# Eight-core decoder block, quantised stage: which engine scales and rounds, row maxima of the context by multiply-and-maximum, another order of the integer turns

## The chip, the cores and the metric

One Trainium2 chip, one program on its 8 cores. A batch row goes to two cores; each works on all 512 tokens of its row up to the second quantised product and then finishes its own 256 tokens. The cores do not talk to each other. The metric is device microseconds (us) of the slowest core. TensorE multiplies and turns (transposes), VectorE, ScalarE and GpSimd do the rest; in the profile they are PE (and PEld for its weight loads), DVE, ACT and POOL.

## The reference, cut to what matters

Three stages follow each other: two layers of retention attention with a GELU network, a quantised expert, and a gated MLP with a router. The change lies in the expert. It is this function, called twice, with `w` the 512 x 512 input and then the 512 x 256 context `ctx`:

```
def _smooth_quant_linear(x, w):
    s = max(sqrt(max(amax(|x|, axis=0), EPS) / max(amax(|w|, axis=0), EPS)), EPS)
    xs, ws = x / s, w * s
    x_scale = max(amax(|xs|, axis=-1), EPS) / 127
    w_scale = max(amax(|ws|, axis=-1), EPS) / 127
    x_q = clip(round(xs / x_scale), -127, 127)
    w_q = clip(round(ws / w_scale), -127, 127)
    return x_q @ w_q.T * x_scale * w_scale.T

gate, up = split(_smooth_quant_linear(norm(x), w), 2)
y = _smooth_quant_linear(silu(gate) * up, ctx)
```

## The kernel before

The text below calls the two calls the first and the second product. In both, column maxima are taken with the columns on the partitions and row maxima with the rows on the partitions, so that TensorE turns every matrix there and back. TensorE also runs `keep_running` products that nobody reads, to fill its idle time.

**First product.** The normalised x lies turned in four PSUM banks (`QUANT_BANKS`, one for each 128 columns). VectorE makes S and 1/S from the maxima (L1397, L1399; GpSimd takes the root, L1693). Then four things run beside each other:

- x is multiplied by 1/S into `q_sT`: columns 0 and 1 by ScalarE (L988), 2 and 3 by VectorE (L1417). TensorE turns them back into `BACK_BANKS` (L638).
- GpSimd multiplies the turned w by S, four times 128x512 (L1712); TensorE turns it back into `W_BACK_BANKS` (L645, L650).
- TensorE spreads S over all partitions into bank 2 (L633). VectorE takes the row maxima of w from |w| (made earlier, L983) times that row: one multiply-and-maximum instruction for each 128 rows (L1421). So it needs no turned w.
- VectorE takes the row maxima of x from the banks (L1426), and makes the scale and its reciprocal of each side (`row_scales`, L1404 and L1406).

Rounding adds and subtracts 1.5 * 2^23. ScalarE adds for w (L996) and for rows 0 to 2 of x (L1000); VectorE adds for row 3 of x (L1429). GpSimd subtracts for w rows 0 to 2 (L1716) and x rows 0 and 1 (L1719); VectorE for w row 3 (L1432), x row 3 (L1434) and x row 2 (L1439). The integers are turned (L660, L675) and clipped by VectorE (w L1437, x L1446). Between the two clips stand four tiny VectorE instructions (L1440 to L1443, 128x2) that prepare the second product, and behind them a fifth (L1448). GpSimd then adds the two halves of the residual into `X2` (128x1024, L1723); that add waits for VectorE's last subtraction (`qx_int` at 2). The product is L685.

**Second product.** VectorE dequantises (L1454, L1458), ScalarE applies Silu (L1006), the result is turned, maxima and S follow as before. ScalarE multiplies the activations by 1/S (L1017), VectorE the turned ctx by S (L1478). Both are turned (L705, L711). VectorE takes row maxima of both from the banks (L1480, L1484). ScalarE rounds x and two row blocks of ctx (L1020, L1024), VectorE the other two (L1490); VectorE subtracts (L1487, L1494). TensorE turns x's integers (L719), spreads ctx's scales (L624), turns ctx's integers (L728); VectorE clips (L1496, L1498). The product is L736.

Each engine runs its own list in order, and the lists are written out by hand: `quant_first` and `quant_second` stand once for each of TensorE, ScalarE and VectorE, and GpSimd's part stands at the end of its list. Semaphores are counted waits, for instance

```
pool.wait_ge(s["qx_int"], 2)
pool.tensor_tensor(X2[:, :, :], X2[:, :, :], q_sT[:, HT:TT, :], ALU.add)
```

Weights for the MLP were loaded by SyncE's queue long before; the change touches no DMA.

Of the kernel before, what the change touches and what calls it, by code (L numbers as in the profile page):

```python
# [5 lines left out]
P = 128  # L6
# [68 lines left out]
def decoder_kernel(nc, x, wa_attn, wb_attn, wa_ffn, wb_ffn, params, b2, consts, decay,  # L75
# [6 lines left out]
    with ExitStack() as ctx:  # L82
# [230 lines left out]
        def _(pe):  # L313
# [313 lines left out]
            def quant_first():  # L627

                pe.wait_ge(s["f_added"], HT * pairs_before(LAYERS * NI))
                keep_running(bank[2], 12)  # L630
                pe.wait_ge(s["qs_s"], 1)
                for k in range(KT):
                    mm = pe.matmul(bank[2][:, k * P:(k + 1) * P], qs[:, S_, k:k + 1].to_broadcast([P, P]), ident[:, :], start=True, stop=True)  # L633
                mm.then_inc(s["qs_row"], 1)
                for k in (0, 2, 1, 3):
                    pe.wait_ge(s["qx_scaled_dve" if k >= 2 else "qx_scaled"], k % 2 + 1)
                    for t in range(TT):
                        mm = pe.transpose(bank[BACK_BANKS[t]][:, k * P:(k + 1) * P], q_sT[:, k, t * P:(t + 1) * P], ident[:, :])  # L638
                        if k == KT - 1:
                            mm.then_inc(s["qx_back"], 1)  # L640

                for k in range(KT):
                    pe.wait_ge(s["qw_scaled"], k + 1)
                    for t in range(TT - 1):
                        mm = pe.transpose(bank[W_BACK_BANKS[t]][:, k * P:(k + 1) * P], wT[:, k, t * P:(t + 1) * P], ident[:, :])  # L645
                        if k == KT - 1:
                            mm.then_inc(s["qw_back"], 1)
                pe.wait_ge(s["qw_rowmax"], TT)
                for k in range(KT):
                    mm = pe.transpose(bank[W_BACK_BANKS[-1]][:, k * P:(k + 1) * P], wT[:, k, (TT - 1) * P:TT * P], ident[:, :])  # L650
                mm.then_inc(s["qw_back"], 1)

                pe.wait_ge(s["qw_round"], 1)
                keep_running(bank[W_BACK_BANKS[0]], 4)
                pe.wait_ge(s["qw_round"], 2)
                for t in range(TT):
                    pe.wait_ge(*((s["qw_int_pool"], t + 1) if t < 3 else (s["qw_int"], 1)))
                    for k in range(KT):
                        at_ = k % 2 * SEQ + t * P
                        mm = pe.transpose(bank[W_BACK_BANKS[k // 2]].bitcast(bf16)[:, at_:at_ + P], q_wint[:, t, k * P:(k + 1) * P], identb[:, :])  # L660
                        if t == TT - 1 and k % 2:
                            mm.then_inc(s["qw_iturned"], 1)
                    if t < TT - 1:
                        pe.wait_ge(s["qw_round"], 3)
                        keep_running(bank[5], 2)

                scale_row(bank[5], range(QI // P))

                pe.wait_ge(s["qx_round"], 2)
                keep_running(bank[BACK_BANKS[0]], 2)  # L670
                for t in (0, 1, 3, 2):
                    pe.wait_ge(*((s["qx_int_pool"], t + 1) if t < 2 else (s["qx_int"], 4 - t)))
                    for k in range(KT):
                        at_ = k % 2 * SEQ + t * P
                        mm = pe.transpose(bank[BACK_BANKS[k // 2]].bitcast(bf16)[:, at_:at_ + P], q_xint[:, t, k * P:(k + 1) * P], identb[:, :])  # L675
                        if t == 2 and k % 2:
                            mm.then_inc(s["qx_turned"], 1)

                keep_running(bank[7], 5)
                pe.wait_ge(s["qx_clip"], 2)  # L680
                pe.wait_ge(s["qw_clip"], 2)
                pe.wait_ge(s["qr_copied"], 1)
                for t in range(TT):
                    for k in range(KT):
                        mm = pe.matmul(bank[2 + t][:, :], q_xT[:, k, t * P:(t + 1) * P], q_wT[:, k, :],  # L685
                                       start=k == 0, stop=k == KT - 1)
                    mm.then_inc(s["q_out"], 1)

            def quant_second():
# [11 lines left out]
                keep_running(bank[7], 10)  # L701
                for k in range(K):
                    pe.wait_ge(s["qx_scaled"], 2 + k + 1)
                    for t in range(HT):
                        mm = pe.transpose(bank[2][:, t * QI + k * P:t * QI + (k + 1) * P], q_sT[:, k, t * P:(t + 1) * P], ident[:, :])  # L705
# [10 lines left out]
                pe.wait_ge(s["qx_int"], 3)  # L716
# [107 lines left out]
        def _(act):  # L824
# [124 lines left out]
            def ffn_item(l, i):  # L949
# [25 lines left out]
                if last and i in (3, 4, 5):  # L975
                    for j in range(2):
                        act.wait_ge(s["qw_turned"], 2 * (i - 3) + j + 1)
                        dst = ctxT[:, j, :] if i == 5 else wT[:, 2 * (i - 3) + j, :]
                        act.activation(dst, bank[4 + j][:, :], ACT.Copy).then_inc(s["qw_copied"], 1)
                if last and i in (5, 6):  # L980
# [4 lines left out]
            def quant_first():  # L985
                act.wait_ge(s["qs_rs"], 1)
                for k in range(2):
# [11 lines left out]
                for t in range(TT - 1):  # L999
# [8 lines left out]
            def quant_second():  # L1008
# [5 lines left out]
                act.wait_ge(s["qs_rs"], 2)  # L1014
                for k in range(K):
                    act.wait_ge(s["q_picked"], k + 1)
                    act.activation(q_sT[:, k, 0:HALF], q_sT[:, k, 0:HALF], ACT.Copy, scale=qs[:, RS, k:k + 1]).then_inc(s["qx_scaled"], 1)  # L1017
                act.wait_ge(s["qx_recip"], 2)
                for t in range(HT):
                    act.activation(q_x[:, t, 0:QI], bank[2][:, t * QI:(t + 1) * QI], ACT.Identity, scale=qs[:, XR, t:t + 1],  # L1020
                                   bias=magic[:, 0:1]).then_inc(s["qx_round"], 1)
                act.wait_ge(s["qw_recip"], 2)
                for t in range(2):
                    act.activation(qw_rows[2][:, t, :], bank[3][:, t * QI:(t + 1) * QI], ACT.Identity,  # L1024
# [41 lines left out]
        def _(dve):  # L1066
# [334 lines left out]
            def row_scales(st, side, n, most, scale, recip):  # L1401
                name = "qx_max" if side == "qx" else "qw_rowmax"
                dve.wait_ge(s[name], {1: TT, 2: TT + (1 if side == "qx" else 2)}[st])
# [4 lines left out]
            def quant_first():  # L1408
# [6 lines left out]
                dve.wait_ge(s["qs_rs"], 1)  # L1415
                for k in range(2, KT):
                    dve.tensor_scalar(q_sT[:, k, :], bank[QUANT_BANKS[k]][:, :], qs[:, RS, k:k + 1], None, ALU.mult).then_inc(s["qx_scaled_dve"], 1)  # L1417
# [6 lines left out]
                for t in range(TT):  # L1424
# [4 lines left out]
                dve.tensor_scalar(q_x[:, TT - 1, :], bank[BACK_BANKS[-1]][:, :], qs[:, XR, TT - 1:TT], MAGIC,  # L1429
                                  ALU.mult, ALU.add).then_inc(s["q_round_dve"], 1)  # L1430
                dve.wait_ge(s["qw_round"], TT)
                dve.tensor_scalar(q_wint[:, TT - 1, :], qw_rows[1][:, TT - 1, :], MAGIC, None, ALU.subtract).then_inc(s["qw_int"], 1)  # L1432
                dve.wait_ge(s["q_round_dve"], 1)
                dve.tensor_scalar(q_xint[:, TT - 1, :], q_x[:, TT - 1, :], MAGIC, None, ALU.subtract).then_inc(s["qx_int"], 1)  # L1434
# [3 lines left out]
                dve.wait_ge(s["qx_round"], TT - 1)  # L1438
                dve.tensor_scalar(q_xint[:, TT - 2, :], q_x[:, TT - 2, :], MAGIC, None, ALU.subtract).then_inc(s["qx_int"], 1)  # L1439
# [4 lines left out]
                for kp in range(2):  # L1444
                    dve.wait_ge(s["qx_turned"], kp + 1)
                    dve.tensor_scalar(q_xT[:, 2 * kp:2 * kp + 2, :], tiles(bank[BACK_BANKS[kp]].bitcast(bf16)[:, :], 2), QMAX, -QMAX, ALU.min, ALU.max).then_inc(s["qx_clip"], 1)  # L1446
# [14 lines left out]
            def quant_second():  # L1461
# [14 lines left out]
                smoothing(2)  # L1476
                for k in range(K):
                    dve.tensor_scalar(ctxT[:, k, :], ctxT[:, k, :], qs[:, S_, k:k + 1], None, ALU.mult).then_inc(s["qw_scaled"], 1)  # L1478
                dve.wait_ge(s["qx_back"], TT + 1)
                dve.tensor_reduce(qs[:, XM, 0:HT], tiles(bank[2][:, :], HT), AX.X, ALU.max, apply_absolute_value=True).then_inc(s["qx_max"], 1)  # L1480
                row_scales(2, "qx", HT, XM, XS, XR)
                for j in range(2):
                    dve.wait_ge(s["qw_back"], TT + j + 1)
                    dve.tensor_reduce(qs[:, WM, 2 * j:2 * j + 2], tiles(bank[3 + j][:, :], 2), AX.X, ALU.max, apply_absolute_value=True).then_inc(s["qw_rowmax"], 1)  # L1484
                row_scales(2, "qw", TT, WM, WS, WR)
                dve.wait_ge(s["qx_round"], TT - 1 + HT)
                dve.tensor_scalar(q_xint[:, 0:HT, 0:QI], q_x[:, 0:HT, 0:QI], MAGIC, None, ALU.subtract).then_inc(s["qx_int"], 1)  # L1487
                dve.wait_ge(s["qw_recip"], 2)
                for t in range(2, TT):
                    dve.tensor_scalar(qw_rows[2][:, t, :], bank[4][:, t % 2 * QI:(t % 2 + 1) * QI], qs[:, WR, t:t + 1], MAGIC,  # L1490
                                      ALU.mult, ALU.add).then_inc(s["q_round_dve"], 1)
                for j in range(2):
                    dve.wait_ge(*((s["q_round_dve"], 3) if j else (s["qw_round"], TT + 2)))
# [109 lines left out]
        def _(pool):  # L1603
# [113 lines left out]
            for t in range(2):  # L1717
# [4 lines left out]
            pool.wait_ge(s["qx_int"], 2)  # L1722
# [79 lines left out]
```

## Time and profile before

| | us |
|---|---|
| three runs | 525.38, 527.64, 528.77 (median 527.64) |
| the profiled execution | 528.93 |
| its span on the slowest core (core 1) | 527.1 |
| spans of the other seven cores | 522.0 to 524.6 |
| PE, DVE, ACT, POOL busy in the span | 500.5, 363.5, 207.8, 240.6 |

Rows below are of core 1. A windows row has the stretch, its length, the busy time (and instructions) of PE, PEld, DVE, ACT and POOL, the granted TensorE clock as a share of full speed, the DMA share and GB/s. In a timeline row the columns are start, duration, engine, line, operation, output and inputs, shapes, count, and in brackets the idle time before it with what ended it. Equal neighbours on an engine are merged, and the duration of a row with xN runs from the first start to the last end; durations overlap the next start a little. PE rows are modelled at their ends.

### The profile page before, as it was taken

The page shows a single profiled execution, that of the slowest core. Times are in us where ns is not written, and L with a number is a line of the kernel's source. Part 1 is how long each engine was busy: PE and PEld are TensorE (multiplying, and loading weights), DVE is VectorE, ACT ScalarE, POOL GpSimd, SP SyncE. Part 2 cuts the span into 40 slices and gives each one's busy share as a digit, 9 for nine tenths or more (in the row PEclk, how much of TensorE's full clock was granted, in tenths as well). Part 3 has the DMA queues.
Part 4 walks back from the last instruction along what each step waited for, and adds up shares of the span by engine and source line. Part 5 has one row for each costly group of instructions (what it writes and reads, how often), then busy time and mean ns, then how long its engine had stood idle before and what let it go on. Part 6 is the DMA issues. An engine that isn't in the chain of part 4 may idle for free.

```text
span 527.1 us, 8820 instructions; the slowest of 8 cores (522.0 to 527.1 us)
## 1 busy us (share of the span) xinstructions
PE 500.5 (95%) x3520; PEld 442.7 (84%) x3520; DVE 363.5 (69%) x578; ACT 207.8 (39%) x395; POOL 240.6 (46%) x178
## 2 busy tenths in 40 slices
PE   6799999999999999999999899999999889999997
PEld 2598999888999988989999899999986446999996
DVE  5847666769656265767666786587587984698883
ACT  2344545473433123454545644144431631343220
POOL 1512763583463264226725742642554601565750
PEclk9889999999999999999999999999999999899999
DMA  8502302424222020022006283212023000243611
GB/s 221 207 1 101 101 1 64 176 82 160 81 81 99 21 80 1 1 77 103 24 0 240 87 304 131 80 58 103 1 81 119 1 1 1 75 161 126 240 41 40
DMA packets 10344, 47.07 MB, mean 89 GB/s; under 512 B 1728, under 2 KB 2112, under 8 KB 5952
## 3 DMA queue, kind: packets, MB, share of 16 engines
q1 hardware_dynamic: 10016, 46.42, 24.7%
q8 instruction: 28, 0.46, 0.4%
q10 hardware_dynamic: 288, 0.09, 0.1%
q14 instruction: 12, 0.10, 0.1%
HBM read 45.99 MB, written 0.52 MB: 88 GB/s over the span
## 4 chain that ended last, share of the span: by engine, by line
PE 70%; DVE 10%; POOL 7%; issue 7%; ACT 3%; DMA 2%; SPq 0%; POOLq 0%; ACTq 0%; DVEq 0%
PE bank L201 21%; PE bank L203 20%; PE bank L202 20%; PE bank L393 2%; PE bank L436 2%; DMA raw_in<-wa_attn_dram 2%; POOL ffn_hidden L1608 1%; POOL w_in L1637 1%; PE bank L420 1%; POOL w_in L1628 1%; POOL y_rstd L1612 1%; PE bank L380 1%; PE bank L443 1%; POOL rstd L1617 1%; POOL w_in L1608 1%
## 5 line engine op out<-in xcount | busy, mean ns | idle before, releaser
L201 PE MATMUL bank<-x_turned,w_in 128*128 128x256 f32 x528 | 152.6, 289 | 0.4 <-issue 0.4
L203 PE MATMUL bank<-x_turned,w_in 128*128 128x256 f32 x528 | 150.6, 285 | 0.0
L202 PE MATMUL bank<-x_turned,w_in 128*128 128x256 f32 x528 | 150.5, 285 | 0.0
L201 PEld LDWEIGHTS bank<-x_turned,w_in 128*128 128x128 f32 x528 | 102.2, 194 | 2.7 <-ACT x_turned L1049 0.9
L202 PEld LDWEIGHTS bank<-x_turned,w_in 128*128 128x128 f32 x528 | 102.4, 194 | 0.9
L1608 POOL TENSOR_TENSOR ffn_hidden<-hidden,one 128x512 fp32r<-128x512 f32 x41 | 49.8, 1217 | 115.1 <-ACT hidden L961 77.3
L203 PEld LDWEIGHTS bank<-x_turned,w_in 128*128 128x128 f32 x528 | 102.3, 194 | 0.0
L1075 DVE TENSOR_TENSOR ffn_hidden<-hidden,ffn_hidden 128x512 fp32r<-128x512 f32 x41 | 55.5, 1362 | 47.7 <-POOL ffn_hidden L1608 47.7
L201 PE MATMUL bank<-w_out,ffn_hidden 128*128 128x512 f32 x164 | 64.6, 394 | 0.0
L202 PE MATMUL bank<-w_out,ffn_hidden 128*128 128x512 f32 x164 | 64.1, 391 | 0.0
L203 PE MATMUL bank<-w_out,ffn_hidden 128*128 128x512 f32 x164 | 63.9, 390 | 0.0
L1637 POOL TENSOR_TENSOR w_in<-raw_in,w_in 128x1024 fp32r<-128x1024 f32 x24 | 62.5, 2603 | 1.9
L961 ACT ACTIVATE hidden<-bank,params 128x256 f32<-128x256 f32 x64 | 30.2, 474 | 71.3 <-PE bank L203 71.2
L1608 POOL TENSOR_TENSOR w_in<-raw_in,one 128x1024 fp32r<-128x1024 f32 x24 | 45.9, 1913 | 11.0 <-DMA raw_in<-wa_attn_dram 7.8
L1075 DVE TENSOR_TENSOR w_in<-raw_in,w_in 128x1024 fp32r<-128x1024 f32 x24 | 45.4, 1896 | 2.2 <-ACT w_in L841 1.7
L847 ACT ACTIVATE w_out<-raw_out 128x1024 fp32r<-128x1024 f32 (+2 forms) x25 | 30.0, 1201 | 32.3 <-PE bank L203 32.3
L201 PE MATMUL bank<-w_in,x_turned 128*128 128x256 f32 x128 | 37.7, 295 | 1.3 <-DVE x_turned L1075 1.1
L1075 DVE TENSOR_TENSOR w_out<-raw_out,w_out 128x1024 fp32r<-128x1024 f32 (+2 forms) x27 | 37.6, 1391 | 1.9 <-ACT w_out L847 1.8
L203 PEld LDWEIGHTS bank<-w_out,ffn_hidden 128*128 128x128 f32 x164 | 30.8, 188 | 6.6
L202 PE MATMUL bank<-w_in,x_turned 128*128 128x256 f32 x128 | 36.2, 282 | 0.0
L203 PE MATMUL bank<-w_in,x_turned 128*128 128x256 f32 x128 | 36.2, 282 | 0.0
L201 PEld LDWEIGHTS bank<-w_out,ffn_hidden 128*128 128x128 f32 x164 | 30.9, 188 | 6.0 <-issue 0.4
(231 smaller groups left out, 921.0 us busy)
## 6 DMA issues: line engine op xcount, KB each, us to landing
raw_in<-wa_mlp_dram SPq DMA_DIRECT2D x9, 1024.0 KB, 5.4
raw_in<-wa_attn_dram SPq DMA_DIRECT2D x8, 1024.0 KB, 5.1
raw_in<-wa_ffn_dram SPq DMA_DIRECT2D x8, 1024.0 KB, 7.5
raw_out<-wb_ffn_dram SPq DMA_DIRECT2D x8, 1024.0 KB, 5.3
raw_out<-wb_mlp_dram SPq DMA_DIRECT2D x9, 512.0 KB, 3.2
raw_out<-wb_attn_dram SPq DMA_DIRECT2D x8, 256.0 KB, 2.7
quant_area_attn<-quant_w_dram SPq DMA_DIRECT2D x1, 1024.0 KB, 7.5
quant_area_attn<-x_rows_dram SPq DMA_DIRECT2D x1, 1024.0 KB, 10.6
```

Of the source, the lines that this page charges most:

```text
L201: pe.matmul(out_, wh, vh, start=start, stop=False)
L202: pe.matmul(out_, wh, vl, start=False, stop=False)
L203: return pe.matmul(out_, wl, vh, start=False, stop=stop)
L380: mm = pe.matmul(bank[4][:, 0:4 * HEAD], kR[:, part, t, :], v, start=(t, part) == (0, 0), stop=(t, part) == (HT - 1, 1))
L393: mm = pe.matmul(bank[2 + r][:, j * HALF:HALF + j * P], kT[rows, n % 2, kp, keys], qT[rows, n % 2, qp, rest], start=(kp, qp) == (0, 0), st ...
L420: mm = pe.matmul(o[:, rest], vH[:, n % 2, t, r, :, :].rearrange("p s n -> p (s n)"), S_diag[:, r, 0, cols], start=t == 0 and h == 0, stop= ...
L436: mm = pe.matmul(bank[5][:, at_:at_ + HEAD], yT[:, r, t * P:(t + 1) * P], centre[:, :], start=True, stop=True)
L847: act.activation(WB[:, g % 2, 0, 0:n], rawB[:, g % 2, 0:n], ACT.Copy).then_inc(s["wb_hi"], 1)
L961: act.activation(hid[:, ft, :], bank[ft][:, 0:HALF], ACT.Gelu_apprx_tanh, bias=b1[:, l * CHUNKS + c, ft:ft + 1]).then_inc(s["f_gelu"], 1)
L1075: return dve.tensor_tensor(dst, full, f(hi), ALU.subtract)
L1608: return pool.tensor_tensor(hi, full, one[:, 0:1].to_broadcast([P, n]), ALU.mult)
L1637: pool.tensor_tensor(WA[:, g % 2, 1, 0:WSPLIT], rawA[:, g % 2, 0:WSPLIT], f(WA[:, g % 2, 0, 0:WSPLIT]), ALU.subtract).then_inc(s["wa_lo_fi ...
```

## The change

- ScalarE scales all four columns of x by 1/S (L988); VectorE's two scalings (L1417) are gone. TensorE turns them in the order 0, 1, 2, 3.
- VectorE adds the rounding constant for x rows 3 and 2 (L1429), ScalarE for rows 0 and 1. VectorE then subtracts for w row 3 and, right behind it, x rows 3, 2 and 1; GpSimd for x row 0 alone. `X2`'s add waits for `qx_int` at 3.
- TensorE turns x's integers in the order 3, 2, 1, 0, into the last two of `BACK_BANKS`, and fills bank 6 in place of bank 7.
- Second product: ScalarE takes |ctx| in the last GELU item, and multiplies the turned ctx by S; VectorE multiplies the activations by 1/S. TensorE spreads S into bank 5, and VectorE takes ctx's row maxima from |ctx| by the multiply-and-maximum instruction (four of 128x256), ahead of x's. VectorE rounds x, ScalarE all of ctx.

```
@@ TensorE quant_first
-                for k in (0, 2, 1, 3):
-                    pe.wait_ge(s["qx_scaled_dve" if k >= 2 else "qx_scaled"], k % 2 + 1)
+                for k in range(KT):
+                    pe.wait_ge(s["qx_scaled"], k + 1)
...
-                pe.wait_ge(s["qx_round"], 2)
+                pe.wait_ge(s["qx_round"], 1)
                 keep_running(bank[BACK_BANKS[0]], 2)
-                for t in (0, 1, 3, 2):
-                    pe.wait_ge(*((s["qx_int_pool"], t + 1) if t < 2 else (s["qx_int"], 4 - t)))
+                for t in (3, 2, 1, 0):
+                    pe.wait_ge(*((s["qx_int"], 4 - t) if t else (s["qx_int_pool"], 1)))
@@ TensorE quant_second
                 keep_running(bank[7], 10)
+                pe.wait_ge(s["qs_s"], 2)
                 for k in range(K):
-                    pe.wait_ge(s["qx_scaled"], 2 + k + 1)
+                    mm = pe.matmul(bank[5][:, k * P:(k + 1) * P], qs[:, S_, k:k + 1].to_broadcast([P, P]), ident[:, :], start=True, stop=True)
+                mm.then_inc(s["qs_row"], 1)
+                for k in range(K):
+                    pe.wait_ge(s["qx_scaled_dve"], k + 1)
...
@@ ScalarE ffn_item
+                if last and i == NI - 1:
+                    act.wait_ge(s["qw_turned"], 6)
+                    act.activation(qw_rows[2], qw_rows[2], ACT.Abs).then_inc(s["qw_abs"], 1)
@@ ScalarE quant_second
                 for k in range(K):
-                    act.wait_ge(s["q_picked"], k + 1)
-                    act.activation(q_sT[:, k, 0:HALF], q_sT[:, k, 0:HALF], ACT.Copy, scale=qs[:, RS, k:k + 1]).then_inc(s["qx_scaled"], 1)
...
+                    act.activation(ctxT[:, k, :], ctxT[:, k, :], ACT.Copy, scale=qs[:, S_, k:k + 1]).then_inc(s["qw_scaled"], 1)
@@ VectorE quant_first
-                dve.wait_ge(s["qs_rs"], 1)
-                for k in range(2, KT):
-                    dve.tensor_scalar(q_sT[:, k, :], bank[QUANT_BANKS[k]][:, :], qs[:, RS, k:k + 1], None, ALU.mult).then_inc(s["qx_scaled_dve"], 1)
...
-                dve.tensor_scalar(q_x[:, TT - 1, :], bank[BACK_BANKS[-1]][:, :], qs[:, XR, TT - 1:TT], MAGIC,
-                                  ALU.mult, ALU.add).then_inc(s["q_round_dve"], 1)
+                for t in (3, 2):
+                    dve.tensor_scalar(q_x[:, t, :], bank[BACK_BANKS[t]][:, :], qs[:, XR, t:t + 1], MAGIC,
+                                      ALU.mult, ALU.add).then_inc(s["q_round_dve"], 1)
                 dve.wait_ge(s["qw_round"], TT)
                 dve.tensor_scalar(q_wint[:, TT - 1, :], qw_rows[1][:, TT - 1, :], MAGIC, None, ALU.subtract).then_inc(s["qw_int"], 1)
-                dve.wait_ge(s["q_round_dve"], 1)
-                dve.tensor_scalar(q_xint[:, TT - 1, :], q_x[:, TT - 1, :], MAGIC, None, ALU.subtract).then_inc(s["qx_int"], 1)
+                for t in (3, 2, 1):
+                    dve.wait_ge(*((s["q_round_dve"], 4 - t) if t > 1 else (s["qx_round"], 2)))
+                    dve.tensor_scalar(q_xint[:, t, :], q_x[:, t, :], MAGIC, None, ALU.subtract).then_inc(s["qx_int"], 1)
...
-                dve.wait_ge(s["qx_round"], TT - 1)
-                dve.tensor_scalar(q_xint[:, TT - 2, :], q_x[:, TT - 2, :], MAGIC, None, ALU.subtract).then_inc(s["qx_int"], 1)
@@ VectorE quant_second
-                    dve.tensor_scalar(ctxT[:, k, :], ctxT[:, k, :], qs[:, S_, k:k + 1], None, ALU.mult).then_inc(s["qw_scaled"], 1)
+                    dve.tensor_scalar(q_sT[:, k, 0:HALF], q_sT[:, k, 0:HALF], qs[:, RS, k:k + 1], None, ALU.mult).then_inc(s["qx_scaled_dve"], 1)
+                for t in range(TT):
+                    dve.tensor_tensor_reduce(out=qw_rows[2][:, t, :], in0=qw_rows[2][:, t, :], in1=bank[5][:, 0:QI], scale=1.0, scalar=0.0,
+                                             op0=ALU.mult, op1=ALU.max, accum_out=qs[:, WM, t:t + 1]).then_inc(s["qw_rowmax"], 1)
+                row_scales(2, "qw", TT, WM, WS, WR)
...
@@ GpSimd
-            for t in range(2):
+            for t in range(1):
                 pool.wait_ge(s["qx_round"], t + 1)
...
-            pool.wait_ge(s["qx_int"], 2)
+            pool.wait_ge(s["qx_int"], 3)
             pool.tensor_tensor(X2[:, :, :], X2[:, :, :], q_sT[:, HT:TT, :], ALU.add).then_inc(s["x2_picked"], 1)
```

## Rows read from the trace of the kernel before

**Rows 1.** Windows: busy time of each engine in the first product and behind the stage

```profile
405.50:418.80 13.30, 11.87 (x94) 8.04 (x95) 12.95 (x33) 8.99 (x12) 10.94 (x10) 1.00 0.01 1
...
442.80:527.10 84.30, 81.09 (x564) 76.04 (x564) 59.39 (x45) 23.96 (x27) 41.40 (x23) 0.98 0.28 107
```

**Rows 2.** Chain of work that ended last: start, us, what

```profile
414.35 1.18 DVE quant_area_h L1434
```

**Rows 3.** Timeline of VectorE, first product

```profile
407.08 0.68 DVE L1421 CUSTOM_DVE_ANT_0 quant_area_attn<-quant_area_attn,bank 128x512 f32<-128x512 f32 x1
...
408.90 0.68 DVE L1421 CUSTOM_DVE_ANT_0 quant_area_attn<-quant_area_attn,bank 128x512 f32<-128x512 f32 x1
...
412.41 0.60 DVE L1404 TENSOR_SCALAR quant_scales<-quant_scales 128x4 f32<-128x4 f32 x1
...
413.26 0.75 DVE L1429 TENSOR_SCALAR quant_area_attn<-bank,quant_scales 128x512 f32<-128x512 f32 x1
...
414.26 1.26 DVE L1434 TENSOR_SCALAR quant_area_h<-quant_area_attn 128x512 bf16<-128x512 f32 x1
415.45 1.27 DVE L1437 TENSOR_SCALAR quant_area_h<-bank 128x1024 bf16<-128x1024 bf16 x2
416.64 0.41 DVE L1439 TENSOR_SCALAR quant_area_h<-quant_area_attn 128x512 bf16<-128x512 f32 x1
416.98 0.15 DVE L1440 TENSOR_TENSOR quant_scales<-quant_scales,own_half 128x2 f32<-128x2 f32 x1
...
417.19 0.13 DVE L1443 TENSOR_TENSOR quant_scales<-quant_scales 128x2 f32<-128x2 f32 x1
...
418.64 0.97 DVE L1448 TENSOR_SCALAR quant_scales<-quant_scales 128x2 f32<-128x2 f32 x1
```

**Rows 4.** Timeline of GpSimd, first product

```profile
405.58 4.03 POOL L1712 TENSOR_TENSOR quant_w_turned<-quant_w_turned,quant_scales 128x512 f32<-128x512 f32 x4 [0.28 <-DVE quant_scales L1397]
410.95 3.03 POOL L1716 TENSOR_TENSOR quant_area_h<-quant_area_attn,magic 128x512 bf16<-128x512 f32 x3 [1.34 <-ACT quant_area_attn L996]
414.12 2.30 POOL L1719 TENSOR_TENSOR quant_area_h<-quant_area_attn,magic 128x512 bf16<-128x512 f32 x2
417.23 2.36 POOL L1723 TENSOR_TENSOR x_affine<-x_affine,quant_area_xt 128x1024 f32<-128x1024 f32 x1 [0.81 <-DVE quant_area_h L1439]
```

**Rows 5.** Timelines of GpSimd and VectorE in the MLP behind the stage

```profile
452.55 2.70 POOL L1637 TENSOR_TENSOR w_in<-raw_in,w_in 128x1024 fp32r<-128x1024 f32 x1
...
453.41 1.86 DVE L1530 TENSOR_TENSOR router_work<-top 128x2 f32<-128x2 f32 x1
```

**Rows 6.** Timeline of ScalarE

```profile
393.32 1.06 ACT L847 ACTIVATE w_out<-raw_out 128x1024 fp32r<-128x1024 f32 x1 [6.12 <-PE bank L203]
...
405.75 1.26 ACT L988 ACTIVATE quant_area_xt<-bank,quant_scales 128x512 f32<-128x512 f32 x2 [10.21 <-DVE quant_scales L1399]
...
413.26 2.12 ACT L1000 ACTIVATE quant_area_attn<-bank,magic,quant_scales 128x512 f32<-128x512 f32 x3 [0.38 <-DVE quant_scales L1406]
```

**Rows 7.** Timeline of PE

```profile
405.56 1.16 PE L633 MATMUL bank<-ident,quant_scales 128*128 128x128 f32 x8 [0.28 <-DVE quant_scales L1397]
...
418.78 3.63 PE L685 MATMUL bank<-quant_area_h 128*128 128x512 bf16 x16 [0.19 <-DVE quant_area_h L1446]
...
431.41 0.40 PE L719 MATMUL bank<-ident_bf,quant_area_h 128*128 128x128 bf16 x4 [1.37 <-DVE quant_area_h L1487]
```

**Rows 8.** Timeline of VectorE, second product

```profile
426.79 0.86 DVE L1478 TENSOR_SCALAR quant_area_attn<-quant_area_attn,quant_scales 128x512 f32<-128x512 f32 x2
...
429.36 1.27 DVE L1484 TENSOR_REDUCE quant_scales<-bank 128x2 f32<-128x512 f32 x2
...
430.96 0.40 DVE L1487 TENSOR_SCALAR quant_area_h<-quant_area_attn 128x512 bf16<-128x512 f32 x1
431.27 0.87 DVE L1490 TENSOR_SCALAR quant_area_attn<-bank,quant_scales 128x256 f32<-128x256 f32 x2
```

**Rows 9.** Windows: the stretch behind the stage in which the granted clock is lowest

```profile
452.00:456.00 4.00, 4.00 (x24) 4.00 (x23) 3.93 (x6) 0.47 (x1) 3.17 (x2) 0.59 0.02 4
```

More of the change, by code:

```diff
@@ L667, in quant_first @@
                 scale_row(bank[5], range(QI // P))
-                pe.wait_ge(s["qx_round"], 2)
+                pe.wait_ge(s["qx_round"], 1)
                 keep_running(bank[BACK_BANKS[0]], 2)
-                for t in (0, 1, 3, 2):
-                    pe.wait_ge(*((s["qx_int_pool"], t + 1) if t < 2 else (s["qx_int"], 4 - t)))
+                for t in (3, 2, 1, 0):
+                    pe.wait_ge(*((s["qx_int"], 4 - t) if t else (s["qx_int_pool"], 1)))
                     for k in range(KT):
                         at_ = k % 2 * SEQ + t * P
-                        mm = pe.transpose(bank[BACK_BANKS[k // 2]].bitcast(bf16)[:, at_:at_ + P], q_xint[:, t, k * P:(k + 1) * P], identb[:, :])
-                        if t == 2 and k % 2:
+                        mm = pe.transpose(bank[BACK_BANKS[2 + k // 2]].bitcast(bf16)[:, at_:at_ + P], q_xint[:, t, k * P:(k + 1) * P], identb[:, :])
+                        if t == 0 and k % 2:
                             mm.then_inc(s["qx_turned"], 1)
-                keep_running(bank[7], 5)
+                keep_running(bank[6], 5)
                 pe.wait_ge(s["qx_clip"], 2)
@@ L715, in quant_second @@
                 keep_running(bank[7], 4)
-                pe.wait_ge(s["qx_int"], 3)
+                pe.wait_ge(s["qx_int"], 4)
                 for k in range(K):
@@ L986, in quant_first @@
                 act.wait_ge(s["qs_rs"], 1)
-                for k in range(2):
+                for k in range(KT):
                     act.activation(q_sT[:, k, :], bank[QUANT_BANKS[k]][:, :], ACT.Copy,
@@ L998, in quant_first @@
                 act.wait_ge(s["qx_recip"], 1)
-                for t in range(TT - 1):
+                for t in range(2):
                     act.activation(q_x[:, t, :], bank[BACK_BANKS[t]][:, :], ACT.Identity, scale=qs[:, XR, t:t + 1],
@@ L1013, in quant_second @@
                     act.activation(q_sT[:, k, 0:HALF], bank[0][:, half_cols(k)], ACT.Copy, scale=qs[:, UP, k:k + 1]).then_inc(s["q_first"], 1)
-                act.wait_ge(s["qs_rs"], 2)
+                act.wait_ge(s["qs_s"], 2)
                 for k in range(K):
-                    act.wait_ge(s["q_picked"], k + 1)
-                    act.activation(q_sT[:, k, 0:HALF], q_sT[:, k, 0:HALF], ACT.Copy, scale=qs[:, RS, k:k + 1]).then_inc(s["qx_scaled"], 1)
[L1018 to L1021, printed above, removed]
+                    act.activation(ctxT[:, k, :], ctxT[:, k, :], ACT.Copy, scale=qs[:, S_, k:k + 1]).then_inc(s["qw_scaled"], 1)
                 act.wait_ge(s["qw_recip"], 2)
-                for t in range(2):
-                    act.activation(qw_rows[2][:, t, :], bank[3][:, t * QI:(t + 1) * QI], ACT.Identity,
+                for t in range(TT):
+                    act.wait_ge(s["qw_back"], TT + t // 2 + 1)
+                    act.activation(qw_rows[2][:, t, :], bank[3 + t // 2][:, t % 2 * QI:(t % 2 + 1) * QI], ACT.Identity,
                                    scale=qs[:, WR, t:t + 1], bias=magic[:, 0:1]).then_inc(s["qw_round"], 1)
@@ L1402, in row_scales @@
                 name = "qx_max" if side == "qx" else "qw_rowmax"
-                dve.wait_ge(s[name], {1: TT, 2: TT + (1 if side == "qx" else 2)}[st])
+                dve.wait_ge(s[name], {1: TT, 2: TT + (1 if side == "qx" else TT)}[st])
                 dve.tensor_scalar(qs[:, scale, 0:n], qs[:, most, 0:n], QEPS, 1.0 / QMAX, ALU.max, ALU.mult).then_inc(s[side + "_scale"], 1)
@@ L1445, in quant_first @@
                     dve.wait_ge(s["qx_turned"], kp + 1)
-                    dve.tensor_scalar(q_xT[:, 2 * kp:2 * kp + 2, :], tiles(bank[BACK_BANKS[kp]].bitcast(bf16)[:, :], 2), QMAX, -QMAX, ALU.min, ALU.max).then_inc(s["qx_clip"], 1)
+                    dve.tensor_scalar(q_xT[:, 2 * kp:2 * kp + 2, :], tiles(bank[BACK_BANKS[2 + kp]].bitcast(bf16)[:, :], 2), QMAX, -QMAX, ALU.min, ALU.max).then_inc(s["qx_clip"], 1)
                 dve.wait_ge(s["qs_up_known"], 4)
@@ L1476, in quant_second @@
                 smoothing(2)
+                dve.wait_ge(s["qs_rs"], 2)
                 for k in range(K):
-                    dve.tensor_scalar(ctxT[:, k, :], ctxT[:, k, :], qs[:, S_, k:k + 1], None, ALU.mult).then_inc(s["qw_scaled"], 1)
+                    dve.wait_ge(s["q_picked"], k + 1)
+                    dve.tensor_scalar(q_sT[:, k, 0:HALF], q_sT[:, k, 0:HALF], qs[:, RS, k:k + 1], None, ALU.mult).then_inc(s["qx_scaled_dve"], 1)
+                dve.wait_ge(s["qs_row"], 2)
+                dve.wait_ge(s["qw_abs"], 3)
+                for t in range(TT):
+                    dve.tensor_tensor_reduce(out=qw_rows[2][:, t, :], in0=qw_rows[2][:, t, :], in1=bank[5][:, 0:QI], scale=1.0, scalar=0.0,
+                                             op0=ALU.mult, op1=ALU.max, accum_out=qs[:, WM, t:t + 1]).then_inc(s["qw_rowmax"], 1)
+                row_scales(2, "qw", TT, WM, WS, WR)
                 dve.wait_ge(s["qx_back"], TT + 1)
@@ L1481, in quant_second @@
                 row_scales(2, "qx", HT, XM, XS, XR)
-                for j in range(2):
[L1483 to L1493, printed above, removed]
+                dve.wait_ge(s["qx_recip"], 2)
+                for t in range(HT):
+                    dve.tensor_scalar(q_x[:, t, 0:QI], bank[2][:, t * QI:(t + 1) * QI], qs[:, XR, t:t + 1], MAGIC,
+                                      ALU.mult, ALU.add).then_inc(s["q_round_dve"], 1)
+                dve.wait_ge(s["q_round_dve"], 2 + HT)
+                dve.tensor_scalar(q_xint[:, 0:HT, 0:QI], q_x[:, 0:HT, 0:QI], MAGIC, None, ALU.subtract).then_inc(s["qx_int"], 1)
+                for j in range(2):
+                    dve.wait_ge(s["qw_round"], TT + 2 * (j + 1))
                     dve.tensor_scalar(q_wint[:, 2 * j:2 * j + 2, 0:QI], qw_rows[2][:, 2 * j:2 * j + 2, :], MAGIC, None, ALU.subtract).then_inc(s["qw_int"], 1)
@@ L1716, in _ @@
                 pool.tensor_tensor(q_wint[:, t, :], qw_rows[1][:, t, :], magic[:, 0:1].to_broadcast([P, DIM]), ALU.subtract).then_inc(s["qw_int_pool"], 1)
-            for t in range(2):
+            for t in range(1):
                 pool.wait_ge(s["qx_round"], t + 1)
```

## The prediction

> **What bounds the kernel now.** I read the spans of the cores first, then the busy times by stage, then the chain of waits inside the stage that is changed, then the timelines of the four engines there. The stage behind the quantised one is bound by TensorE, busy 81.1 of 84.3 us [rows 1], so whatever the quantised stage loses or gains passes to the end of the kernel nearly whole. In the first product VectorE is the engine to watch: busy 12.95 of 13.30 us [rows 1]. "Busy" holds stalls too. The chain gives 1.18 us to L1434 [rows 2], a subtraction of 128x512. The same form at L1439 takes 0.41 [rows 3]. The difference has a pattern: L1434 ends at 415.52, and GpSimd's first L1719, which is half of a pair that began at 414.12 and lasted 2.30, ends about 415.25 [rows 4]. L1404, 128x4, takes 0.60, where L1440, 128x2, takes 0.15, and ends at 413.01, as the second of GpSimd's three L1716 does. L1448, 128x2, takes 0.97 and ends at 419.61; GpSimd's L1723 ends at 419.59. So certain VectorE instructions stand still until the running GpSimd instruction is over. L1437 (from a PSUM bank, 1.27 for two beside L1719) and L1421 (one operand in a bank, 0.68) do not. I therefore cost the change with GpSimd's timeline laid beside VectorE's.
>
> **First product, part by part.** Times are on core 1's clock, before against after.
>
> *Scaling.* Removed: L1417, two VectorE instructions, after which L1421 began at 407.08 [rows 3]. Now L1421 waits only for the S row, which TensorE ends at 406.72 [rows 7]: 0.3 us earlier. ScalarE issues four instead of two; two take 1.26 from 405.75 [rows 6], so four at most 2.52, to 408.27, and TensorE's last turn of x ends by 408.8. That is up to 0.4 later than with four shared out, but VectorE needs these banks only behind the w maxima at 409.8, and w's last turn waits for GpSimd's fourth scaling at 409.61 [rows 4] as before. Cost: nothing, and up to 0.4 if that cover were gone.
>
> *The 0.3 us that VectorE gains is lost again.* Four L1421 step by 0.61 (407.08 to 408.90 in three steps [rows 3]), so L1404 for w would start at 409.3, inside GpSimd's fourth scaling, and be released at 409.61: a gain of 0.1. The x maxima end at 412.2, and the next L1404 is asked for at 412.3 and released by GpSimd's second L1716, again near 412.9. The reciprocal of x's scale lands 0.1 earlier at best, at 413.15.
>
> *Rounding and subtracting.* VectorE now issues two L1429. The row began at 413.26, and the instruction behind it at 413.93, so 0.67 each: from 413.2 to 414.5. Then come four subtractions in a row. GpSimd has one of x's left, started when ScalarE's first L1000 lands (0.71 each of three in 2.12 [rows 6]), so from about 414.05, and 1.01 long (a third of L1716's 3.03 [rows 4]), until 415.05. The first subtraction is held from 414.5 to 415.05 and ends at 415.35; three more step by 0.34 (416.64 to 416.98 [rows 3]). At 416.3 VectorE starts the w clips, two in 1.2, where it started them at 415.45 before. So at 417.5 it stands where it stood at 416.64 plus the 0.34 of L1439, at 416.98: 0.5 us late. What hides behind this: GpSimd, with one subtraction less, is free from 415.05.
>
> *The moved wait of GpSimd's add.* This is the term that counts. Before, `X2`'s add waited for L1439, the last VectorE work ahead of L1440; the add began at 417.23, and L1443, the last of the tiny four, at 417.19 [rows 3, 4]. They slipped in ahead of it by 0.04 us. After, the third subtraction of x ends at 416.36, before both clips, so the add starts at about 416.54 and lasts 2.36, to 418.9. L1440 is asked for at 417.5. It is a TENSOR_TENSOR with both inputs in SBUF, and the trace of before has no L1440 beside an add. Nearest rows: L1530, the same operation on 128x2, took 1.86 and ended at 455.27 with GpSimd's L1637 at 455.25 [rows 5]; L1448 was held by this very add. From both sides: held not at all, 0; held to the end, 1.4. I take 1.4, by L1530. Behind it on VectorE's list stand L1441 to L1443 (0.28 in all) and the x clips (1.27, as L1437), and TensorE's product waits for those. 418.9 + 0.28 + 1.27 = 420.45, so L685 starts at 420.5 instead of 418.78 [rows 7]: **+1.7 us**. With no hold of the four it would be 419.1, +0.3; with no hold at all, 418.6, -0.2.
>
> The Trainium skill bears on it ("SBUF — State Buffer", Who interferes with whom): a VectorE instruction with two SBUF inputs contends with a GpSimd instruction that reads SBUF, whichever is first keeps the shared pair of ports for its whole length, and one with a single SBUF input outside the two-port modes is free. By that rule L1440 is held and a reciprocal would not be, which is +1.7; if only scalar instructions were held, +0.3. L1530 agrees with it.
>
> **Second product.** ScalarE's |ctx| is one 128x1024 instruction of about 1.06 ahead of L847, before which ScalarE sat idle 6.12 us [rows 6]: nothing; were that idle gone, 1.06. From 1/S on, VectorE did before: two L1478 (0.86), a wait for the turned activations, their maxima, ctx's maxima (1.27 for two, 0.64 each), scales behind either, then L1487 at 430.96 [rows 8]. A pair of scales costs 0.40: 0.25 from L1404's end at 413.01 to L1429 at 413.26, and 0.15 as L1440 [rows 3]. After: two scalings of 128x256 (0.15 to 0.47 each, between the 128x2 forms and a full L1478; I take 0.27, about half an L1478 with its start), four multiply-and-maximum of 128x256 (0.30 to 0.61 each; I take 0.34), scales, x maxima 0.64, scales, two roundings of x (0.87, as L1490), and the subtraction. The S row costs TensorE four of the eight pieces that took 1.16 [rows 7], 0.65 from S, which stands just ahead of L1478's start at 426.79, so it is ready at 427.4, when the scalings end. 427.45 + 4 x 0.34 + 0.40 + 0.64 + 0.40 + 0.87 = 431.1 for the subtraction, against 430.96, and some hundredths at each of three new waits: **+0.2 us**. ctx's integers come earlier, but TensorE turns them behind x's integers and the scale row, as before, so L719 at 431.41 [rows 7] moves to 431.6 and all behind it. Bounds: with the low ends -0.2, with the high ends +1.3; were ctx's side the late one in truth, -0.6.
>
> **Sum.** 1.7 + 0.2 = +1.9 us. The profiled execution took 528.93 (its span 527.1 and 1.83 around it), 1.29 above the median of the three runs, so 530.8 there; on the median of 527.64 it is 529.5, +0.36%. That is under 1%, about what a measurement of this kernel can tell from no change.
>
> **Rivals.**
>
> *The tiny four are not held.* Then +0.3 + 0.2 = +0.5, 528.1. For: before, no L1440 ever stood beside the add. Against: L1530. It decides if L1440 starts at once at 417.5.
>
> *Faster: VectorE's load decides.* The first product sheds two scalings (2 x 0.67) and takes on one rounding (0.67) and one subtraction (0.34), -0.3 on an engine that is 97% busy; the second product ends on ctx's side, -0.6. Together -0.9, 526.7. For: the busy share. Against: it needs both no hold and a TensorE that does not wait for x's integers in the second product; L719 waited 1.37 us for just those. It decides from the point where L685 starts before 418.78.
>
> *A lower clock behind the stage.* The granted clock averaged 0.59 of full speed in 452 to 456 us [rows 9], part of it at the lower of its two levels, after the thin TensorE work of the stage. The change leaves TensorE idle some 2 us before L685 (filling work ends near 418.4). One more such stretch costs 4 x 0.41 = 1.6 us: 531.1; two, 532.7. Against: the slowest core has its stretch already, and the clock stood at 1.00 all through the first product [rows 1].
>
> **How the numbers follow.** Forecast 0.53, not held 0.20, faster 0.12, clock 0.15. Predicted 529.5. The range takes in the faster case (526.7) and two lower stretches of the clock (532.7), and some of the spread of the three runs, 3.4 us: 526.3 to 533.0. Slower by over 1% (beyond 532.9) needs a second loss of the clock or the second product's high end on top: 0.06. Faster by over 1% (below 522.4) needs more than all of the faster case: 0.02. Within 1%: 0.92.
>
> **What would show it.** Right: a VectorE TENSOR_TENSOR of 128x2 of over 1 us that ends with GpSimd's `X2` add, and the first product's L685 some 1.7 us later after the S row than before; the first of the four subtractions longer than 0.8 us, the other three 0.42; in the second product, four short multiply-and-maximum instructions and L719 later after 1/S by 0.2 to 0.3. Wrong: the tiny four at 0.15 each; the add starting behind the clips; L685 at or before its old distance from the S row; in the second product, TensorE waiting for ctx's integers instead of x's.

## The result and the profile after

The changed kernel takes 530.74 us (median of 5; 529.81 to 531.34) against 527.64: ratio 1.0060, 95% interval [1.0035, 1.0085], so 1.8 to 4.5 us slower. The forecast was 529.5, +1.9 us, range 526.3 to 533.0.

The profiled execution took 531.27 us; its slowest core is core 7, span 529.5. Its times can't be laid beside core 1's of before as they stand, so distances are compared, counted from S (here the start of the instruction that makes S: VectorE's L1397, now L1400). VectorE's timeline in the first product answers to [rows 3]:

```profile
404.09 0.17 DVE L1400 TENSOR_SCALAR quant_scales<-quant_scales 128x4 f32<-128x4 f32 x1 [1.13 <-POOL quant_scales L1697]
...
405.51 0.69 DVE L1421 CUSTOM_DVE_ANT_0 quant_area_attn<-quant_area_attn,bank 128x512 f32<-128x512 f32 x1 [1.04 <-PE bank L633]
...
411.01 0.76 DVE L1407 TENSOR_SCALAR quant_scales<-quant_scales 128x4 f32<-128x4 f32 x1
...
412.02 1.41 DVE L1430 TENSOR_SCALAR quant_area_attn<-bank,quant_scales 128x512 f32<-128x512 f32 x2
413.35 0.85 DVE L1433 TENSOR_SCALAR quant_area_h<-quant_area_attn 128x512 bf16<-128x512 f32 x1
414.12 1.08 DVE L1436 TENSOR_SCALAR quant_area_h<-quant_area_attn 128x512 bf16<-128x512 f32 x3
...
416.32 1.42 DVE L1440 TENSOR_TENSOR quant_scales<-quant_scales,own_half 128x2 f32<-128x2 f32 x1
...
417.87 1.27 DVE L1446 TENSOR_SCALAR quant_area_h<-bank 128x1024 bf16<-128x1024 bf16 x2
```

GpSimd's beside it [rows 4]:

```profile
412.88 1.04 POOL L1723 TENSOR_TENSOR quant_area_h<-quant_area_attn,magic 128x512 bf16<-128x512 f32 x1
415.37 2.35 POOL L1727 TENSOR_TENSOR x_affine<-x_affine,quant_area_xt 128x1024 f32<-128x1024 f32 x1 [1.46 <-DVE quant_area_h L1436]
```

L1440, the first of the tiny four, took 0.15 before and takes 1.42. It ends at 417.74, 0.02 after GpSimd's add. Two smaller holds are seen too: L1433, a subtraction that takes 0.85 where the three behind it take 1.08 together, ends 0.28 after GpSimd's L1723 (413.92); and L1407 takes 0.76 (L1404 took 0.60 before). TensorE in both products [rows 7]:

```profile
419.20 3.63 PE L685 MATMUL bank<-quant_area_h 128*128 128x512 bf16 x16 [1.65 <-DVE quant_area_h L1446]
...
429.45 1.03 PE L602 MATMUL bank<-ident_bf 128*128 128x512 bf16 x4
432.37 0.40 PE L723 MATMUL bank<-ident_bf,quant_area_h 128*128 128x128 bf16 x4 [1.89 <-DVE quant_area_h L1495]
...
434.77 1.91 PE L602 MATMUL bank<-ident_bf 128*128 128x512 bf16 x4
436.48 1.06 PE L740 MATMUL bank<-quant_area_h 128*128 128x512 bf16 x4
```

The first product starts 15.11 us after S (13.45 before): **+1.66**. The second product has two surprises. The turn of x's integers (L723) starts 5.44 after the second S, at 426.93, against 4.90 before: +0.54. And four filling products (L602) take 1.91 us, where four took 1.03 ahead of L723. The windows view shows why (columns as in [rows 1]):

```profile
432.00:436.00 4.00, 3.63 (x23) 2.80 (x24) 2.01 (x5) 0.60 (x1) 0.00 (x0) 0.64 0.00 0
```

The granted clock averages 0.64 there, and 0.93 in the 4 us behind: together a stretch of 3.4 us at the lower level, 1.2 GHz, inside the second product. Cores 3, 6 and 7 show it, the other five do not. From S to the MLP's first product it is 37.45 to 37.48 us on all eight cores before, 39.50 to 39.51 on five after, and 40.92 to 41.00 on three. So the change costs +2.04 by itself and some 1.45 more on cores where the clock falls there. VectorE's second product [rows 8]:

```profile
427.57 0.61 DVE L1480 TENSOR_SCALAR quant_area_xt<-quant_area_xt,quant_scales 128x256 f32<-128x256 f32 x2 [0.27 <-DVE quant_scales L1402]
428.10 0.41 DVE L1484 CUSTOM_DVE_ANT_0 quant_area_attn<-quant_area_attn,bank 128x256 f32<-128x256 f32 x1
...
429.58 0.17 DVE L1407 TENSOR_SCALAR quant_scales<-quant_scales 128x4 f32<-128x4 f32 x1
...
431.89 0.43 DVE L1495 TENSOR_SCALAR quant_area_h<-quant_area_attn 128x512 bf16<-128x512 f32 x1
```

### The profile page after: what moved, and what is told of

The parts are those of the page before. It is cut to its first block, busy times and chain, and to the rows that moved or that the text cites. A ratio compares the mean times of both kernels' runs of the same rounds, so it can differ in the third digit from the quotient of the medians.

```text
span 529.5 us, 8837 instructions; the slowest of 8 cores (524.7 to 529.5 us)
## 1 busy us (share of the span) xinstructions
PE 501.7 (95%) x3524; PEld 443.4 (84%) x3524; DVE 361.6 (68%) x584; ACT 209.3 (40%) x397; POOL 240.2 (45%) x177
## 4 chain that ended last, share of the span: by engine, by line
PE 70%; POOL 9%; DVE 8%; issue 7%; ACT 3%; DMA 2%; SPq 1%; POOLq 0%; ACTq 0%; DVEq 0%
PE bank L201 21%; PE bank L203 20%; PE bank L202 20%; DMA raw_in<-wa_attn_dram 2%; PE bank L436 2%; PE bank L393 2%; POOL w_in L1641 1%; POOL ffn_hidden L1612 1%; POOL w_in L1612 1%; PE bank L420 1%; POOL w_in L1632 1%; POOL y_rstd L1616 1%; PE bank L380 1%; SPq L290 1%; PE bank L443 1%
## 5 line engine op out<-in xcount | busy, mean ns | idle before, releaser
L1078 DVE TENSOR_TENSOR w_in<-raw_in,w_in 128x1024 fp32r<-128x1024 f32 x24 | 46.5, 1940 | 3.2 <-ACT w_in L845 1.7
L201 PE MATMUL bank<-w_in,x_turned 128*128 128x256 f32 x128 | 38.2, 298 | 2.3 <-DVE x_turned L1078 2.0
L203 PE MATMUL bank<-w_in,x_turned 128*128 128x256 f32 x128 | 36.7, 287 | 0.0
L202 PE MATMUL bank<-w_in,x_turned 128*128 128x256 f32 x128 | 36.7, 287 | 0.0
```

The costliest lines, as they stand in the source:

```text
L201: pe.matmul(out_, wh, vh, start=start, stop=False)
L202: pe.matmul(out_, wh, vl, start=False, stop=False)
L203: return pe.matmul(out_, wl, vh, start=False, stop=stop)
L1078: return dve.tensor_tensor(dst, full, f(hi), ALU.subtract)
```

## The experiments

All ratios are to the kernel before, with their 95% intervals. "Low clock" counts the cores of one profiled execution whose granted clock falls between the two products or inside the second; a fall inside the first product (e2) is told in the text.

| kernel | ratio | S to first product | second S to x's turn | low clock |
|---|---|---|---|---|
| before | 1 | 13.45 | 4.91 | 0 of 8 |
| changed | 1.0060 [1.0035, 1.0085] | 15.11 | 5.44 | 3 |
| e1 tiny four late | 1.0039 [1.0022, 1.0057] | 13.66 | 5.44 | 2 |
| e2 add early | 1.0042 [1.0028, 1.0057] | 15.40 | 4.90 | 0 |
| e3 first product only | 1.0036 [1.0019, 1.0053] | 15.11 | 4.90 | 0 |
| e4 second product only | 1.0019 [1.0000, 1.0038] | 13.45 | 5.45 | 3 |
| e5 changed, more filling | 1.0030 [1.0018, 1.0042] | 15.11 | 5.44 | 0 |
| e6 before, more filling | 1.0005 [0.9993, 1.0018] | 13.45 | 4.91 | 0 |
| e7 before, less filling | 1.0021 [1.0004, 1.0038] | 13.45 | 4.91 | 5 |
| e8 before, holds avoided | 0.9998 [0.9983, 1.0013] | 13.38 | 4.91 | 0 |
| e9 e4, waits moved | 1.0004 [0.9988, 1.0020] | 13.45 | 5.25 | 0 |
| e10 changed, mended | 1.0013 [0.9999, 1.0027] | 13.66 | 5.25 | 0 |

Distances are those of most cores; a few cores lack the record of the first matmul and read 0.2 higher.

**e1, the hold taken out of the path.** The changed kernel, in VectorE's list:

```
+                [the two x clips]
                 [the tiny four, L1440 to L1443]
-                [the two x clips]
```

> The changed kernel with one edit: VectorE's four tiny instructions (128x2) stand behind the two x clips instead of ahead of them. Theory (GpSimd's add holds the first of them, and everything behind it waits): from the start of S to the first product's start on TensorE, 15.11 us in the changed kernel, falls by the hold and the four themselves, 1.35 + 0.2, to 13.6; the tiny four are held no more, or held where nobody waits. The median falls by 1.5 us, to some 529.2. Rival (the first product is late for its longer VectorE list, and the hold covers a wait that is there anyway): the clips then wait for turned integers, and the distance stays above 14.5 us. On the clock: if the 1.65 us for which TensorE is idle ahead of the first product bring the lower clock into the second product (three of eight cores in the changed kernel's profile), no core shows it there now, and the time falls by up to 1.4 more; if they do not, some cores still show it.

VectorE's timeline on its slowest core (core 1), then TensorE's:

```profile
414.78 1.27 DVE L1439 TENSOR_SCALAR quant_area_h<-bank 128x1024 bf16<-128x1024 bf16 x2
416.06 1.29 DVE L1442 TENSOR_SCALAR quant_area_h<-bank 128x1024 bf16<-128x1024 bf16 x2
417.27 0.15 DVE L1443 TENSOR_TENSOR quant_scales<-quant_scales,own_half 128x2 f32<-128x2 f32 x1
```

```profile
417.41 3.63 PE L685 MATMUL bank<-quant_area_h 128*128 128x512 bf16 x16 [0.19 <-DVE quant_area_h L1442]
```

The clips follow each other, and the distance falls by 1.45, to 13.66. So the hold was the loss; of the first product's 1.66 only 0.21 is left for its longer list. TensorE's idle time ahead of L685 falls from 1.65 to 0.19, and two cores still show the low clock: it does not come from there.

**e2, the kernel before with the add released earlier.**

```
-            pool.wait_ge(s["qx_int"], 2)
+            pool.wait_ge(s["qx_int"], 1)
```

> The kernel before with one edit: GpSimd's add of X2 waits for the first of VectorE's two x subtractions (qx_int at 1), not the last. Theory: the add starts at the end of GpSimd's own second subtraction, some 0.8 us earlier than before, and holds VectorE's last subtraction (128x512) to its end, over 2 us instead of 0.41; the first product starts 1.5 to 2.0 us later after S (13.45 before), and the median rises by 1.5 to 2 us with nothing else changed. Rival (the order of the wait does not matter, the loss is in the longer VectorE list): within 0.3 us of before.

GpSimd's and VectorE's timelines on core 3:

```profile
412.19 2.34 POOL L1723 TENSOR_TENSOR x_affine<-x_affine,quant_area_xt 128x1024 f32<-128x1024 f32 x1
```

```profile
412.45 2.36 DVE L1439 TENSOR_SCALAR quant_area_h<-quant_area_attn 128x512 bf16<-128x512 f32 x1
```

L1439, 0.41 in [rows 3], takes 2.36, and the first product starts 1.95 late. One number in one wait does what the whole first half of the change did. Its time holds more than that: TensorE now waits 1.97 us for the last row of x's integers,

```profile
414.87 0.40 PE L675 MATMUL bank<-ident_bf,quant_area_h 128*128 128x128 bf16 x4 [1.97 <-DVE quant_area_h L1439]
```

and on four of eight cores the clock falls in the first product (0.86 granted in 412 to 424, 1.00 on the other four).

**e3 and e4, one product of the change at a time.** The edits are the diff's parts `quant_first` with GpSimd, and `quant_second` with ScalarE's |ctx|.

> The first product of the changed kernel with the second product of the kernel before. By the two profiles: S to the first product 15.1 us, second S to the second product's x integers turned 4.9 us as before. Theory: median 1.7 us over the kernel before, 529.3, and 1.4 more where the lower clock falls into the second product. If the second product's part of the change is what brings the lower clock there (TensorE idle 1.89 us ahead of the turn of x's integers), no core shows it here.

> The first product of the kernel before with the second product of the changed kernel. By the two profiles: S to the first product 13.45 us as before, second S to the turn of x's integers 5.44 us against 4.91. Theory: median 0.4 to 0.5 us over the kernel before, 528.1. If the second product's part brings the lower clock on some cores, 1.4 us more there, 529.5; if it needs the idle time ahead of the first product, none here.

The parts add up within their intervals: 0.36% and 0.19%, together 0.55%, against 0.60% for the whole. The low clock inside the second product belongs to the second part alone (3 of 8 cores in e4, none in e3).

**e5 and e7, the filling ahead of the turn of x's integers.**

```
 e5, in the changed kernel                    e7, in the kernel before
-                keep_running(bank[7], 4)    -                keep_running(bank[7], 4)
+                keep_running(bank[7], 11)
                 pe.wait_ge(s["qx_int"], 4)                   pe.wait_ge(s["qx_int"], 3)
```

> The changed kernel with seven more filling products ahead of the turn of x's integers in the second product (11 instead of 4), where TensorE sat idle 1.89 us. Theory (that idle stretch, made longer by the second product's part of the change, brings the lower clock into the second product on some cores): no core shows the lower clock between the second S and the second product's start, where three of eight did in the changed kernel; all distances else as there (S to the first product 15.11, second S to the turn 5.44). The time falls by up to 1.4 us where the slowest core had it, the median to some 529.5. Rival (the clock falls there for another reason, such as the idle time ahead of the first product): some cores still show it there.

> The kernel before without the four filling products ahead of the turn of x's integers, so that TensorE idles some 2.2 us there instead of 1.37. Theory: the lower clock now falls into the second product on some cores, as in the changed kernel, and costs 1.4 us there; on the other cores all distances stay as before (13.45, 4.91, 2.81). Rival: no core shows it there and the time stays.

TensorE's turn in e5 (core 4) and in e7 (core 4):

```profile
430.43 0.40 PE L723 MATMUL bank<-ident_bf,quant_area_h 128*128 128x128 bf16 x4 [0.38 <-DVE quant_area_h L1495]
```

```profile
431.11 0.40 PE L718 MATMUL bank<-ident_bf,quant_area_h 128*128 128x128 bf16 x4 [2.23 <-DVE quant_area_h L1486]
```

Idle 0.38: no core of eight. Idle 2.23: five of eight, 1.34 us each from S to the MLP, and the turn itself starts on time. So this one stretch of idle time brings it on or keeps it away, in either kernel. The other executions agree: of the five kernels in which TensorE idles 1.89 to 2.23 us at one turn of x's integers (changed, e1, e2, e4, e7), 17 of 40 cores fall in the stage; of the seven in which no such wait of the stage is above 1.71, none of 56. Which cores of the five fall stays open.

**e6, the same medicine for the kernel before.** 13 for 10, 9 for 4 and 22 for 20 filling products.

> The kernel before with more filling products: 13 instead of 10 ahead of the activations' turn, 9 instead of 4 ahead of the turn of x's integers, 22 instead of 20 ahead of the MLP's turn. Theory (idle TensorE in the stage is followed by the lower clock some 33 us behind the first product, five of eight cores in the profile of before, 1.5 us each): fewer cores show it, and the median falls by up to 1.5 us, to 526.4 at best; the distances inside the stage stay within 0.1 us. Rival (the fall behind the stage does not hang on these idle stretches): as many cores show it, and the time stays.

Three cores instead of five show the lower clock behind the stage, and the time stays: 1.0005. The expected gain did not come.

**e8, the holds avoided in the kernel before.** The tiny four behind the x clips, and the row scales of x as four 128x1 instructions.

> The kernel before with two edits that follow from the holds: the tiny four behind the x clips, and the scale of x's rows as four instructions of 128x1 instead of one of 128x4, which GpSimd held for 0.6 us. Theory: the 128x1 instructions are not held (0.07 us each behind one another), the reciprocal comes 0.2 to 0.3 us earlier, the tiny four leave the path; S to the first product falls from 13.45 to 13.0 to 13.3. That is under 0.1% of the time, so the median shows nothing. Rival (128x1 is held like 128x4): the distance stays at 13.4.

VectorE's timeline on core 4:

```profile
411.33 0.34 DVE L1406 TENSOR_SCALAR quant_scales<-quant_scales 128x1 f32<-128x1 f32 x4
```

GpSimd ran its three subtractions from 409.87 to 412.90 beside it: not held, 0.34 instead of 0.60. But the distance fell by 0.07 only, less than expected: a later subtraction on VectorE (L1435, 0.61) was held instead.

**e9, the second wait.** In e4's kernel:

```
+                dve.wait_ge(s["q_picked"], K)
                 smoothing(2)
                 dve.wait_ge(s["qs_rs"], 2)
                 for k in range(K):
-                    dve.wait_ge(s["q_picked"], k + 1)
```

> The kernel with the first product of before and the second product of the changed kernel, with one edit: VectorE's waits for its own picked activations stand ahead of the smoothing factor's instruction, where they are long fulfilled, instead of between the wait for 1/S and each scaling. In the changed kernel VectorE sat idle 0.27 us ahead of its first scaling. Theory (the second wait behind a wait that has just ended costs about 0.24 us): idle some 0.03 to 0.1 us there, second S to the turn of x's integers 5.2 instead of 5.45. Rival (the idle time is the reciprocal's own way to the next instruction): 0.27 and 5.45 as before. The time cannot show it: within 0.2% of the kernel before, or 1.4 us more where the lower clock falls into the second product.

The idle time falls from 0.27 to 0.06 and the turn comes at 5.25. But S itself starts 0.08 later, so from S to the MLP 0.12 is won (37.74 against 37.86).

**e10, everything mended.**

> The changed kernel with the three edits together: the tiny four behind the x clips, ten filling products instead of four ahead of the turn of x's integers in the second product, and the waits for the picked activations ahead of the smoothing factor. Theory: S to the first product 13.66 (15.11 in the changed kernel, 13.45 before), second S to the turn 5.2 (5.44, 4.91), no lower clock inside the second product. From S to the MLP's first product 37.8 us against 39.5 to 41.0 in the changed kernel and 37.46 before: the median 0.4 us above the kernel before, ratio 1.001, no difference that can be measured.

37.95 us from S to the MLP, 0.15 above the expected 37.8, against 39.50 or more; 1.0013. No version tried beats the kernel before beyond its interval; e6, e8, e9 and e10 can't be told from it.

## Why the prediction was right, and where it was short

**The moved wait of the add: right, in place and size.** +1.66 for +1.7, L1440 at 1.42 for a hold of 1.4. e1 takes it away, e2 makes it alone. The rival that the tiny four would not be held falls, and so does the faster case.

**The 0.3 us of VectorE lost again: right.** L1421 starts 1.42 after S instead of 1.75, and L1430 7.93 after S in both kernels: not even the 0.1 remained. What is held depends on the shape: the row scale's 128x4 form took 0.60 before and 0.76 after, while four 128x1 in e8 took 0.34 beside the same GpSimd work. The Trainium skill ("VectorE: DVE Perf Modes", What auto-detection actually checks) lets an instruction with one source run in the two-port mode where source and destination lie in SBUF and their outermost dimensions larger than one are both even or equal. The traces agree for 128x4.

**The second product: the term +0.2 was too small.** At the turn it measured +0.54. Two pieces of that were missing. VectorE stood idle 0.27 behind 1/S where some hundredths were allowed for; e9 shows 0.21 of it to be the second wait behind the first. And the four multiply-and-maximum instructions took 1.48 from first start to the next instruction where 4 x 0.34 = 1.36 was put: the last one's accumulator read was left out. TensorE won 0.14 back between the turn and the product (2.67 against 2.81 on cores at full clock), so ctx's integers had held it up a little after all. From the second S to the product that makes 8.11 against 7.72, +0.39 where +0.2 was put, and +2.04 for the whole stage against +1.9.

**The clock: the right price, the wrong place and the wrong idle time.** The rival had another low stretch behind the stage, brought by TensorE's idle time ahead of L685. It came inside the second product, on three of eight cores, and hangs on the idle time ahead of the turn of x's integers (1.37 before, 1.89 after; e5 and e7), which the change made longer by the very 0.5 us that was mis-sized. 1.45 us where it strikes, for the 1.6 that was put. With +2.04 on every core and +3.5 on those, the measured +1.8 to +4.5 is accounted for. The forecast of 529.5 lies 1.2 below the measured median because it held nothing for the clock; only the range had room for it. The idle time ahead of L685, which the rival blamed, brought no fall: it is 1.65 in e3 and e5 too, where no core shows one inside the stage.

**Open:** what decides the lower clock behind the stage (five of eight cores before, seven changed, three in e6, six in e5). More filling did not move the time there, and its cause was not settled.

## What to carry to other kernels

Before an instruction on GpSimd is released earlier, look at what VectorE issues while it runs. Here a 128x2 TENSOR_TENSOR took 1.42 us instead of 0.15 and a 128x512 subtraction 2.36 instead of 0.41, each held until GpSimd's add was over, and all that stood behind them on VectorE's list waited too. Tiny bookkeeping belongs where nobody waits, behind the work of the path: that alone took 1.45 us off the way to the first product (e1). And a few tenths of a microsecond of new idle time on TensorE can cost more than themselves: here 0.52 us more ahead of one turn (1.37 to 1.89) was followed by the lower clock, 1.45 us, on three of eight cores.

## What was not expected

In the second product, a second wait right behind one that had just ended cost VectorE about 0.2 us (0.27 idle with it, 0.06 without). It is not so everywhere: ahead of the changed kernel's first L1421 two waits stand as well, and it starts at 405.51, 0.04 after the end of TensorE's S row in the trace. What makes the difference stays open. And e2's fall of the clock came in the first product, where the kernel before and the changed one show 1.00 on all cores in 412 to 424: behind another turn of x's integers and another wait, of 1.97 us, than the one that the change made longer.
